# The first two gate/up units of a fused attention and FFN layer, computed in two halves of 256 rows

**Trace summary.** How to read it: one execution, slowest core, us unless ns; L and a number is a source line. 1 busy time by engine, 2 the same in 40 slices (tenths; PEclk the granted TensorE clock), 3 DMA queues, 4 the chain that set the end, 5 groups by cost and what they waited for, 6 DMA issues and landing times.

```text
span 2032.9 us, 26540 instructions; the slowest of 8 cores (2027.3 to 2032.9 us)
## 1 busy us (share of the span) xinstructions
PE 1995.3 (98%) x10192; PEld 913.3 (45%) x10192; DVE 702.0 (35%) x901; ACT 652.9 (32%) x1198; POOL 93.3 (5%) x177
## 2 busy tenths in 40 slices
PE   4999999999999999999999999999999999999998
PEld 2444444444444444444444444444444444444444
DVE  4455528888899861111111111111111002030303
ACT  3444479999999910001001001010010000000001
POOL 1000000000000010000000000000000000000000
PEclk9999999999999999999999999999999999999999
DMA  9843430122221351221221221221222326252522
GB/s 206 161 125 101 97 88 17 42 53 53 53 53 43 63 104 42 101 86 63 83 83 65 81 83 68 77 83 73 73 83 77 131 73 187 73 178 81 176 73 73
DMA packets 108875, 179.16 MB, mean 88 GB/s; under 512 B 63824, under 2 KB 76624, under 8 KB 98256
## 3 DMA queue, kind: packets, MB, share of 16 engines
q0 software_dynamic: 31648, 119.55, 19.5%
q1 hardware_dynamic: 75952, 57.68, 11.1%
q10 hardware_dynamic: 1152, 0.23, 0.1%
HBM read 115.57 MB, written 12.58 MB: 63 GB/s over the span
## 4 chain that ended last, share of the span: by engine, by line
PE 97%; ACT 1%; DVE 1%; issue 1%; DMA 0%; DVEq 0%; SPq 0%; ACTq 0%
PE PS L444 18%; PE PS L448 18%; PE PS L464 16%; PE PS L281 11%; PE PS L361 9%; PE PS L320 7%; PE PS L425 5%; PE PS L292 5%; PE PS L478 5%; PE PS L387 1%; PE PS L265 1%; DMA x_t<-x_in 0%; PE PS L346 0%; ACT E L862 0%; ACT xn_t L796 0%
## 5 line engine op out<-in xcount | busy, mean ns | idle before, releaser
L444 PE MATMUL PS<-xnT_lo,wgu 128*128 128x512 bf16 x1696 | 383.4, 379 | 0.0
L448 PE MATMUL PS<-xnT_lo,wgu 128*128 128x512 bf16 x1696 | 383.4, 379 | 0.0
L614 DVE SCALAR_TENSOR_TENSOR E<-f_bc,rS,E 128x1024 bf16<-128x1024 f32 x256 | 312.5, 1278 | 1.7
L719 DVE SCALAR_TENSOR_TENSOR fuse_d<-PS,suv,silu_t 128x512 bf16<-128x512 f32 x106 | 79.6, 751 | 651.8 <-ACT silu_t L879 651.8
L862 ACT ACTIVATE E<-PS,shift 128x1024 bf16<-128x1024 f32 x256 | 284.6, 1122 | 5.7 <-PE PS L361 2.1
L879 ACT ACTIVATE silu_t<-PS,sgv 128x512 f32<-128x512 f32 x106 | 72.8, 687 | 651.8 <-PE PS L448 651.8
L464 PE MATMUL PS<-wdb,fuse_d 128*128 128x512 bf16 x1248 | 275.2, 379 | 0.0
L448 PEld LDWEIGHTS PS<-xnT_lo,wgu 128*128 128x128 bf16 x1696 | 166.0, 98 | 200.1
L444 PEld LDWEIGHTS PS<-xnT_lo,wgu 128*128 128x128 bf16 x1696 | 165.9, 98 | 200.2
L361 PE MATMUL PS<-rnT,rnTq 128*128 128x512 bf16 x768 | 229.1, 380 | 4.3 <-ACT PS L862 1.1
L464 PEld LDWEIGHTS PS<-wdb,fuse_d 128*128 128x128 bf16 x1248 | 122.1, 98 | 147.2
(11 more groups left out here) (93 smaller groups left out, 1200.2 us busy)
## 6 DMA issues: line engine op xcount, KB each, us to landing
wgu<-wgu_in POOLq DMA_DIRECT2D x64, 1024.0 KB, 4.9
wdb<-wd_in POOLq DMA_DIRECT2D x64, 512.0 KB, 3.5
x_t<-x_in SPq DMA_DIRECT2D x15, 1024.0 KB, 6.2
whT<-wt_in POOLq DMA_DIRECT2D x8, 1024.0 KB, 22.1
xr_t<-x_in SPq DMA_DIRECT2D x32, 256.0 KB, 5.6
out<-outs_t SPq DMA_DIRECT2D x31, 256.0 KB, 3.4
ws<-ws_in POOLq DMA_DIRECT2D x18, 256.0 KB, 10.3
s_dram<-s_stage SPq DMA_DIRECT2D x8, 512.0 KB, 2.6
```

The lines of the kernel that those rows point to most:

```text
L444: t.matmul(PS[:, pg:pg + 512], w[:, 0, k, :], xnT_lo[:, k, 512 * half:512 * (half + 1)], start=(k == 0), stop=(k == 15))
L448: mm = t.matmul(PS[:, pg + 512:pg + 1024], w[:, 1, k, :], xnT_lo[:, k, 512 * half:512 * (half + 1)], start=(k == 0), stop=(k == 15))
L614: v.scalar_tensor_tensor(E[:, e_slot(h, row), :], f_bc[:, :], rS[h % 2][:, rb:rb + 1], E[:, e_slot(h, row), :], ALU.add, ALU.mult).then_in ...
L719: v.scalar_tensor_tensor(fuse_at(blk)[:, 512 * half:512 * (half + 1)], PS[:, pu:pu + 512], suv[:, blk:blk + 1], silu_t[u % 2][:, :], ALU.m ...
```

**Timings so far.**

| what | value |
|---|---|
| time, median of 3 runs | 2033.18 us (2031.36 to 2033.77) |
| profiled execution | 2034.49 us |
| span of its slowest core (core 4) | 2032.9 us |
| spans of the 8 cores | 2027.3 to 2032.9 us |
| TensorE (PE) busy | 1995.3 us, 98% |
| VectorE (DVE) busy | 702.0 us, 35% |
| ScalarE (ACT) busy | 652.9 us, 32% |
| share of PE in the chain that ended last | 97% |

**Task.**

```python
xn = layernorm(x)                                  # x: (4, 2048, 2048) f32
# attention: one projection for q, k and v, 16 heads of 128
w = (xn @ W.T) split into heads
q, k, v = rms_norm(w) * g1, rms_norm(w) * g2, rms_norm(w) * g3
att = q @ k.T / sqrt(128)
score = softmax(att, axis=-1) + softmax(att, axis=-2)
s = (score @ v) merged @ W
# FFN with int8 weights, 2048 -> 8192 -> 2048
fuse = silu((xn @ w_gate) * s_gate) * ((xn @ w_up) * s_up)
g = silu((fuse @ w_down) * s_down)
out = x + s * g
```

**Change tried.** TensorE turns only tiles 0 and 1 first. It then computes gate and up of block 0 for rows 0 to 255, turns tile 2, computes block 1 for rows 0 to 255, turns tile 3, and then computes both blocks for rows 256 to 511. The matmuls of these two units have 256 columns in place of 512, and there are 128 of them in place of 64; each weight is loaded twice. Tile 0 is now copied by VectorE and tile 1 by ScalarE, tile 2 by VectorE, and tile 3 by both, two groups each. Tiles 2 and 3 are both turned into the PSUM banks that tile 0 used. GpSimd requests the two blocks of gate/up weights when tile 1 of x has landed, and W when tile 2 has.

```diff
         def turn_bank(tb, grp):
-            return (2 + 4 * (tb % 2) + grp) % 8
+            return (2 + 4 * (tb == 1) + grp) % 8
...
             def turn_xn(tb, grp):
                 t.wait_ge(sem["xn_set"], tb + 1)
                 if tb >= 2:
-                    t.wait_ge(sem["xnT_set" if tb == 3 else "xnT_copied"], grp + 1)
+                    t.wait_ge(sem["xnT_set"], 4 * (tb - 2) + grp + 1)
...
-            for tb in range(4):
+
+            def first_matmuls(b, up, half):
+                ofs = 512 * ((6 + 2 * b + up) % 8) + 256 * half
+                for k in range(16):
+                    if b == 0 and up == 0 and half == 1 and k % 4 == 0:
+                        if k < 8:
+                            t.wait_ge(sem["xnT_copied"], 5 + k // 4)
+                        else:
+                            t.wait_ge(sem["xnT_set"], 7 + k // 4)
+                    mm = t.matmul(PS[:, ofs:ofs + 256], wgu_first[b][:, up, k, :],
+                                  xnT_lo[:, k, 256 * half:256 * (half + 1)],
+                                  start=(k == 0), stop=(k == 15))
+                if half:
+                    mm.then_inc(sem["first_up" if up else "first_gate"], 1)
+
+            for tb in range(2):
                 for grp in range(4):
                     turn_xn(tb, grp)
-            t.wait_ge(sem["xnT_set"], 8)
-            t.wait_ge(sem["xnT_copied"], 7)
+            t.wait_ge(sem["xnT_set"], 4)
+            t.wait_ge(sem["xnT_copied"], 4)
             for b in range(2):
                 t.wait_ge(sem[f"first_in{b}"], 16)
                 for up in range(2):
-                    ofs = 512 * ((6 + 2 * b + up) % 8)
-                    for k in range(16):
-                        if b == 0 and up == 0 and k == 12:
-                            t.wait_ge(sem["xnT_set"], 9)
-                        mm = t.matmul(PS[:, ofs:ofs + 512], wgu_first[b][:, up, k, :],
-                                      xnT_lo[:, k, 0:512], start=(k == 0), stop=(k == 15))
-                    mm.then_inc(sem["first_up" if up else "first_gate"], 1)
+                    first_matmuls(b, up, 0)
+                for grp in range(4):
+                    turn_xn(2 + b, grp)
+            t.wait_ge(sem["xnT_set"], 8)
+            for b in range(2):
+                for up in range(2):
+                    first_matmuls(b, up, 1)
...
-            for tb in range(4):
+            for tb in range(2):
                 stats(tb)
-            for tb in (1, 2):
-                for grp in range(4):
-                    copy_xnT(tb, grp)
-            copy_xnT(3, 3)
+            for grp in range(4):
+                copy_xnT(0, grp)
+            for tb in range(2, 4):
+                stats(tb)
+            for grp in range(4):
+                copy_xnT(2, grp)
+            for grp in range(2, 4):
+                copy_xnT(3, grp)
             gains()
...
-            normalize(0)
+            for tb in range(2):
+                normalize(tb)
             for grp in range(4):
-                copy_xnT(0, grp)
-            for tb in range(1, 4):
+                copy_xnT(1, grp)
+            for tb in range(2, 4):
                 normalize(tb)
-            for grp in range(3):
+            for grp in range(2):
                 copy_xnT(3, grp)
...
-            g.wait_ge(x_ld[2], 16)
+            g.wait_ge(x_ld[1], 16)
             for b in range(2):
                 g.dma_start(out=wgu_first[b][:, :, :, :],
                             in_=wgu_in[b, :, :, :, :]).then_inc(sem[f"first_in{b}"], 16)
+            g.wait_ge(x_ld[2], 16)
```

**Effect.** New time over old: 0.9987, so close to no change.

The changed kernel takes 2030.35 us (median of 22 runs, 2029.35 to 2031.24) where the kernel before took 2033.07 us in the same comparison (2031.36 to 2034.36). The ratio is 0.9987, with a 95% interval of 0.9981 to 0.9993: 2.7 us less, about half of the 5.0 us forecast.

What follows compares the result with a forecast made beforehand. TensorE was taken to bound the kernel, its start set by tile 3 of x: first units ending at 43.0 not 48.39 gain 5.4 us, less 0.4 for small waits, so 2033.2 - 5.0 = 2028.2 us, between 2026.0 and 2032.3.

Steps and rivals of the forecast that it cites:

- What moves TensorE's start on the projection moves the end by as much: Behind the opening TensorE alone bounds, 286 projection matmuls of 0.216 us each, so a shifted start shifts the end equally.
- TensorE waits for all four tiles; the halves take tiles 2 and 3 out of its way: First gate/up matmul waits until 33.59 us for four tiles of x; the change puts half these matmuls before tiles 2, 3.
- 2 had been allowed: Landing of tile 3 of x: 2 us later allowed, weights sharing DMA engines with tile 2; still normalized by 33.
- The weights take 8.5 to 10.4 us from the request, so asking at 14.1 brings them by 22.6 to 24.5: First gate/up weights: requested when tile 1 landed, 14.09 and not 18.41 us, they land 8.5 to 10.4 us later.
- start forecast at 24.0: First half matmul of gate/up: starts at 24.0 us, with tiles 0 and 1 turned and copied by 23.2.
- 14.8 + 3.7 + 0.5 = 19.0: First units: 14.8 us of matmuls, slow start included, two groups of turns, about 0.5 us for tile 3's copies; end 43.0.
- the rival at 0.16 us: 256-column matmuls expose weight loads, 0.16 us not 0.108, 6.7 us over 128; with late tile 3, 2037 us; slower: chance 0.05.
- its wait for tile 3: Second part of the slower case: a late tile 3 of x makes TensorE wait 2 us more; slower had chance 0.05.
- 1.86 each: Turns of tiles 2 and 3 between the half units: two groups, at most 1.86 us each.
- The second block of W will not make TensorE wait, the bytes ahead of it are the same: Projection's W: second block landed at 42.55 us before, TensorE would ask at 44.7; same bytes ahead, so no wait.

**Why the forecast had the direction and about twice the size.**

**Main cause of the gain.** TensorE reaches the projection 2.5 us sooner on the mean of the eight cores (46.3 to 43.8 us), and nothing takes that back: the mean span of all runs is 2.4 us less and the median time 2.7 us. It comes from the halves alone, with the turns and copies arranged for them: TensorE no longer waits for tiles 2 and 3 before it starts (first matmul at 25.6 in place of 31.1 on the mean). With the weights requested as late as before the change and the halves kept, the kernel took 2029.9 us (ratio 0.9984), as good as with the early request. With the early request alone and whole matmuls it took 2034.6 us (ratio 1.0006), no gain.

**"What moves TensorE's start on the projection moves the end by as much" was right while W is in place.** On cores that do not wait for W the span minus the end of the first units is 1982 to 1983 us in each of the profiles named here after the change, whether the units end at 39.9 or at 45.6.

**"TensorE waits for all four tiles; the halves take tiles 2 and 3 out of its way" was right.** Before, the first matmul started at 33.59 on core 4, after tile 3 had landed at 24.03 and gone through its chain. After, it starts at 27.21, and tile 3, which lands at 25.34 and is normalized by 32.1, is turned at 37.1 without a wait. Tile 3 was late by 1.3 us where 2 had been allowed; the reason given, that the weights would share the DMA engines with tile 2, the rows do not bear out, since the weights had moved nothing yet when tile 2 had landed, at 19.1.

**"The weights take 8.5 to 10.4 us from the request, so asking at 14.1 brings them by 22.6 to 24.5" was the step that failed.** They took 12.3 us from a request at 14.83, and landed at 27.1, as they had before at 26.9. The 8.5 us were used as if they belonged to the load, whenever it was asked for. In the kernel before they were in part a wait as well: the request went out at 18.41, hardly anything of it moved up to 22 us, tile 3 of x landed at 24.03, and the weights 2.9 us behind it. On the eight cores they were 5.9 to 9.1 us for the first block. These are the DMA queues of the kernel before on core 4, from 20 to 22 us and then from 22 to 24 us (queue, kind: packets, MB, share of 16 engines; q1 carries x, q0 GpSimd's requests):

```profile
q1 hardware_dynamic: 33, 0.24, 40.7%
...
q0 software_dynamic: 4, 0.03, 6.9%
...
q0 software_dynamic: 65, 0.52, 65.1%
```

At the sooner request two tiles of x were still to land in place of one, the second at 25.34, and the weights came 1.8 us behind it. The queues of core 4 in the changed kernel, from 18 to 20 us and then from 22 to 24 us, show it (q10 is taken to be the small tables that ScalarE requests):

```profile
q1 hardware_dynamic: 48, 0.38, 88.2%
q10 hardware_dynamic: 50, 0.02, 17.5%
...
q0 software_dynamic: 76, 0.61, 76.4%
...
q1 hardware_dynamic: 19, 0.07, 11.0%
```

In the first stretch, 3 to 5 us after the request, the profile has no line for q0 at all; it moves once x has run down. With tile 3 of x held back until the weights had landed, the same two stretches are:

```profile
q0 software_dynamic: 42, 0.34, 43.8%
...
q0 software_dynamic: 164, 0.73, 104.6%
```

and the weights landed 9.4 us after the request. The Trainium skill, page "DMA: Bandwidth & Descriptors", section "Queues, rings and completion order", says that each DMA engine goes round-robin between the queues it has work for, a packet at a time. The trace agrees for q1 and q10, with 48 and 50 packets in the same 2 us. By that rule the weights too should have had a share from when their packets were ready; this trace does not show that share before 20 us, and the measurement decides.

**The sum, term by term, on core 4:** start forecast at 24.0, measured 27.21, 3.2 us late; the length forecast as 14.8 + 3.7 + 0.5 = 19.0, measured 18.3, 0.7 us short; end 43.0 against 45.5. That is one core; on the mean of the eight the first matmul started at 25.6 and the units ended at 43.8. Within the length, the matmuls are not what was feared. The last 64, of 256 columns each, took 7.20 us, or 0.110 us each if 0.27 us is taken off for the last one's own duration: the weight loads are hidden, and the rival at 0.16 us, a price that no row had shown, falls, as does its wait for tile 3. The Trainium skill, page "TensorE: Matmul & The Clock Gate", section "Wait — 56ns, not 53.3ns?", gives columns / 2.4 GHz + 2.5 ns between two starts; worked out for 256 columns, that is an estimate of 0.109 us. The trace agrees, with its 0.110 us. The turns cost 0.9 and 1.0 us and not 1.86 each. What grew is the slow start: 5.66 us for the first 32 matmuls and 3.49 for the next 32, 2.2 us more, where the 14.8 us held 1.0 (64 matmuls at 0.216 us are 13.8).

**"The second block of W will not make TensorE wait, the bytes ahead of it are the same" was right for that block and missed the last one.** In the changed kernel the second block is there by 43.3 on core 4, and no core waits for it. Had the weights landed in time, W would have taken part of the gain. With the matmuls of the first units reading the identity, so that no landing was waited for, the units ended 2.6 us sooner still (41.2), but TensorE then waited 0.8 to 2.4 us for W, mostly for its last block at some 84 to 87 us, and the mean span fell by 0.7 us only, to a time of 2029.5. With the wait for the end of W put off by one unit as well, the time was 2028.6 us against 2033.8 (ratio 0.9975), the forecast's size; four cores still waited for W. So two loads stand in the way of the forecast's 5 us, one behind the other: first the weights, then W.

**What stays open:** why GpSimd's queue moves almost nothing while x's has two tiles, or one, still to move. That it does, and that holding a tile of x back releases it, is shown. GpSimd made its request at the same time in both, 14.83 and 14.80, so a fixed time that it needs for it does not explain the difference; whether the engines' order does, or a making of the descriptors that x's traffic slows, was not tried.

**What to carry to other kernels.**

A time from request to landing holds only for the traffic it was measured under. Before a request is moved ahead, look at what is queued at the new moment, and reckon the landing from those loads, not from the old request. When a stage is to start sooner, follow every load it consumes to its last block: the next bound here was 40 us further on, and took back 1.5 of the 2.6 us that the opening gained without the wait for the weights. And subtract two stages, not two spans: this pair of profiles differed by 5.0 us, of which the change made some 2.9.

**What the runs showed of the hardware.**

- After a request at 14.83 us, with two tiles of 1 MB still to come on the queue of x (core 4 of the changed kernel), the queue of GpSimd's weights moved nothing up to 20 us, 0.05 MB from 20 to 22 us, and then 0.61 MB in the next 2 us. A request 3.6 us sooner landed 0.2 us later.
- The profile grants the full clock, 1.00, which is the level of 2.4 GHz, over the whole of the first units, yet the first 15 matmuls came at some half of the later pace. Stretches of the changed kernel, core 4, these matmuls alone (columns as in the stretches above):

```profile
27.20:30.20 3.00, 2.99 (x15) 1.00 1.17 234
30.20:32.70 2.50, 2.50 (x19) 1.00 1.25 208
33.60:37.00 3.40, 3.39 (x32) 1.00 1.11 155
38.40:45.00 6.60, 6.60 (x61) 1.00 1.18 162
```

Fifteen starts in 3 us, after 4.5 us of idling, and 61 in 6.6 us later. The idle time just before does not set the size alone: the first 32 took 5.66 us after 4.5 us of idling, 5.24 us after 1.7 us with tile 3 held back, and 6.26 us after 1.0 us where they read the identity. The column of the granted clock does not show a slow start of this kind; the counts do.
- In the profiled execution of the kernel before, the granted clock of core 4 fell to 0.81 to 0.86, between the two levels, for some 15 us in the attention, while TensorE was busy without a break; in that of the changed kernel it stayed at 1.00.
